# The residual x is added by TensorE behind the loop instead of by VectorE inside it

## The diff under test

GpSimd's copy of x, TensorE's transposes back and VectorE's base_of go. In the loop ScalarE writes base_sb = yb * H_post straight from PSUM, in eight instructions at slice 10 of the next step in place of one copy. xT is no longer overwritten: the tiles of y that come back from DRAM go to parts of wg, wu and bg, and all loads for the part behind the loop start after the last gate and up product. There, for every tile, TensorE starts the sum in PSUM with four products of xT's blocks with the identity and one product of the base. For the tiles 13 to 15, which VectorE mixes, it leaves that sum in PSUM, and VectorE's first write of each stream reads it from there.

```diff
--- before.py
+++ after.py
@@ -149,7 +149,6 @@
         prod = l1("prod", [P, 2, C1], F32)
         y1 = l1("y1", [P, 2, T1, D], F32)
         yT = l1("yT", [P, T1, KT, P], F32)
-        xc = l1("xc", [P, KT, C1], F32)
         ad = l1("ad", [P, B1, 2, FT * RANK], F16)
         bd = l1("bd", [P, G1, D], F16)
         ta_f = l1("ta_f", [P, T1 * 2 * 4, RANK], F32)
@@ -161,7 +160,6 @@
         base_sb = l1("base_sb", [P, T1, D], F32)
         term = l1("term", [P, TERMS, D], F32)
         xpre = l1("xpre", [P, T1, P], F32)
-        yb = l1("yb", [P, T1, P], F32)
         ssq = l1("ssq", [P, 2, T1], F32)
         sq_junk = l1("sq_junk", [P, T1, D], F16)
         ms = l1("ms", [P, T1], F32)
...
@@ -831,18 +829,23 @@
             group_of = [g for g, (first, end) in enumerate(GROUPS) for _ in range(first, end)]
             loaded = [sum(16 * (t < DIRECT) + 16 * (t < NT - T1) for t in range(*g)) for g in GROUPS]
 
+            def shelf(at):
+
+                w = (wg, wu, bg)[at // 10]
+                flat = w[:].rearrange("p g n -> p (g n)") if at >= 20 else w[:].rearrange("p h k f -> p (h k f)")
+                return flat[:, at % 10 * 2 * D:(at % 10 + 1) * 2 * D].bitcast(F32)
+
             def tail_y(t):
 
-                if t >= DIRECT:
-                    return y1[:, t // T1 % 2, t % T1, :]
-                return xT[:, t // 3, t % 3 * D:(t % 3 + 1) * D]
+                return y1[:, t // T1 % 2, t % T1, :] if t >= DIRECT else shelf(t)
 
             def tail_mix(t):
 
-                if t >= NT - T1:
-                    return base_sb[:, t % T1, :]
-                w, at = (wg, t) if t < 10 else (wu, t - 10)
-                return w[:].rearrange("p h k f -> p (h k f)")[:, at * 2 * D:(at + 1) * 2 * D].bitcast(F32)
+                return base_sb[:, t % T1, :] if t >= NT - T1 else shelf(DIRECT + t)
+
+            def late_sum(t):
+
+                return (p_gu[:, 0], p_gu[:, 1], p_m1)[t - EARLY - ACT_LATE]
 
             @block.sync
             def _(sp):
@@ -873,21 +876,15 @@
                         sp.dma_start(base_tok[(n * T1 + t) * P:(n * T1 + t + 1) * P, :],
                                      base_sb[:, t, :]).then_inc(base_kept, 16)
 
-                def load_y():
-
-                    sp.wait_ge(xc_up, N1 - 1)
-                    sp.wait_ge(x_hi, N1)
-                    sp.wait_ge(x_lo, N1)
+                def load_tail():
+
+                    sp.wait_ge(gu_ps, N1 * FT)
                     for p in range(2):
                         sp.wait_ge(y_kept[p], DIRECT // 2 * 16)
-                    for t in range(DIRECT):
-                        sp.dma_start(tail_y(t), y_tok[t * P:(t + 1) * P, :]).then_inc(tail_in[group_of[t]], 16)
-
-                def load_base():
-
-                    sp.wait_ge(gu_ps, N1 * FT)
                     sp.wait_ge(base_kept, (NT - T1) * 16)
                     for t in range(NT - T1):
+                        if t < DIRECT:
+                            sp.dma_start(tail_y(t), y_tok[t * P:(t + 1) * P, :]).then_inc(tail_in[group_of[t]], 16)
                         sp.dma_start(tail_mix(t), base_tok[t * P:(t + 1) * P, :]).then_inc(tail_in[group_of[t]], 16)
 
                 def tail_store(t, by, count):
@@ -901,11 +898,9 @@
                     gather_down(n)
                     if n + 1 < N1:
                         gather_bg(n + 1)
-                    else:
-                        load_y()
                     if n:
                         keep_base(n - 1)
-                load_base()
+                load_tail()
                 for t in kept[:EARLY]:
                     tail_store(t, mix_sb, t + 1)
                 for n in range(NT - EARLY):
@@ -931,32 +926,22 @@
                     pool.tensor_tensor(xs1[:, par, 1], xT[:, :, bass.ds(n * C1, C1)], xs1[:, par, 0],
                                        ALU.subtract).then_inc(x_lo, 1)
 
-                def keep_x(n):
-
-                    pool.tensor_copy(xc[:], xT[:, :, bass.ds(n * C1, C1)]).then_inc(xc_up, 1)
-
-                def step(n, par, first=False, second=False):
+                def step(n, par):
                     for f in range(FT):
                         m = rows_of(f)
-                        if f == 1 and not (first or second):
-                            pool.wait_ge(xb_ps, (n - 1) * T1)
                         pool.wait_ge(act_hi, n * FT + f + 1)
                         pool.tensor_tensor(acts[0:m, 1, f, :], prod[0:m, (par * FT + f) % 2, :], acts[0:m, 0, f, :],
                                            ALU.subtract).then_inc(act_lo, 1)
                         if f == 3:
                             x_low(n + 1, 1 - par)
-                        if f == 1 and not first:
-                            keep_x(n - 1)
 
                 pool.wait_ge(got_first_a, (G1 - SP_AG) * 32)
                 pool.wait_ge(got_first_b, (G1 - SP_BG) * 32)
-                step(0, 0, first=True)
-                step(1, 1, second=True)
+                step(0, 0)
+                step(1, 1)
                 with pool.Fori(1, N1 // 2) as s:
                     step(2 * s, 0)
                     step(2 * s + 1, 1)
-                pool.wait_ge(xb_ps, (N1 - 1) * T1)
-                keep_x(N1 - 1)
 
             @block.scalar
             def _(act):
@@ -1031,9 +1016,15 @@
                     nc.scalar.copy(xpre[:].rearrange("p t c -> p (t c)"), p_m2[:, 0:C1]).then_inc(xp_sb, 1)
 
                 def y_out(n):
+
                     act.wait_ge(yb_ps, n + 1)
-                    wait(act, base_up, n)
-                    nc.scalar.copy(yb[:].rearrange("p t c -> p (t c)"), p_m2[:, C1:2 * C1]).then_inc(yb_sb, 1)
+                    wait(act, base_kept, n * T1 * 16)
+                    for t in range(T1):
+                        for i in range(4):
+                            last = nc.scalar.activation(
+                                base_sb[:, t, i * P:(i + 1) * P], p_m2[:, C1 + t * P:C1 + (t + 1) * P], ACT.Identity,
+                                scale=hpp[:, t, 1, i:i + 1])
+                    last.then_inc(base_up, 1)
 
                 def step(n, par, first=False):
                     for f in range(FT):
@@ -1263,18 +1254,6 @@
                 def x_pre(m, par):
                     finish(pre_streams(m, par))
 
-                def base_of(m):
-
-                    dve.wait_ge(yb_sb, m + 1)
-                    dve.wait_ge(xb_ps, m * T1 + T1)
-                    wait(dve, base_kept, m * T1 * 16)
-                    for t, back in enumerate((p_m1, p_m2)):
-                        for i in range(4):
-                            last = nc.vector.scalar_tensor_tensor(
-                                base_sb[:, t, i * P:(i + 1) * P], yb[:, t, :], hpp[:, t, 1, i:i + 1],
-                                back[:, i * P:(i + 1) * P], ALU.mult, ALU.add)
-                    last.then_inc(base_up, 1)
-
                 def gated(group):
 
                     n = group[1] - group[0]
@@ -1287,19 +1266,21 @@
 
 
                     for t in tiles:
-                        y_t, mix_t = place(t)
+                        y_t, mix_t, begun = place(t)
+                        dve.wait_ge(xb_ps, t - EARLY - ACT_LATE + 1)
                         for k in range(4):
                             for i in range(4):
                                 o = mix_t[:, i * P:(i + 1) * P]
                                 ins = nc.vector.scalar_tensor_tensor(
-                                    o, y_t[:, k * P:(k + 1) * P], hg[:, t, 4 * i + k:4 * i + k + 1], o,
-                                    ALU.mult, ALU.add)
+                                    o, y_t[:, k * P:(k + 1) * P], hg[:, t, 4 * i + k:4 * i + k + 1],
+                                    o if k else begun[:, i * P:(i + 1) * P], ALU.mult, ALU.add)
                                 if k == 3 and i == 3:
                                     ins.then_inc(mixed, 1)
                                 yield ins if i == 3 and k < 3 else None
 
                 def in_tail(t):
-                    return tail_y(t), tail_mix(t)
+                    sums = late_sum(t)
+                    return tail_y(t), tail_mix(t), (sums[:] if t == NT - 1 else sums.rearrange("p w n -> p (w n)"))
 
                 def finish(turns):
 
@@ -1336,8 +1317,6 @@
                     for g, steps in enumerate(CHAIN_STEPS):
                         if n in steps:
                             advance((g,), CHAIN_DOWN[g][0])
-                    if n:
-                        base_of(n - 1)
                     dve.wait_ge(td_ps, n + 1)
                     wait(dve, td_hi, 2 * n)
                     nc.vector.tensor_tensor(
@@ -1376,7 +1355,6 @@
 
                 last = len(GROUPS) - 1
                 advance((last,), TAIL_BESIDE, pre_streams(N1 - 1, 1))
-                base_of(N1 - 1)
                 advance((last,), 2 * ROUNDS)
                 gated(GROUPS[last])
                 dve.wait_ge(tail_in[last], loaded[last])
@@ -1465,17 +1443,6 @@
```

(41 more changed lines are left out.)

## The computation

```python
# layer 0: x = x + ffn(lora(x));   layer 1:
y = down(silu(gate(x)) * up(x))                    # three LoRA products per sequence, [2048, 512]
y_norm = y * rsqrt(mean(y * y) + eps)
H_res  = (1 - g) * I + g * sinkhorn_log(y_norm @ W_res.T + H_res_base)   # 4x4 per token, 50 iterations
H_pre  = softmax(y_norm @ W_pre.T + ...);  H_post = softmax(y_norm @ W_post.T + ...)
streams = y.reshape(B, T, 4, 128)
yb      = einsum('btnc,btn->btc', streams, H_pre) @ W_branch
mixed   = einsum('btij,btjc->btic', H_res, streams) + einsum('btc,btn->btnc', yb, H_post)
out     = x + mixed.reshape(B, T, 512)
```

## The kernel as it stood

| | before |
|---|---|
| median of the timed runs | 722.38 us |
| profiled execution | 725.42 us |
| its span | 723.8 us |
| mean granted TensorE clock | 0.922 |
| PE / DVE / ACT / POOL busy share of the span | 85% / 65% / 40% / 25% |
| ScalarE's terms of 128x128 behind the loop (L1112), 192 of them | 57.3 us busy, 0.30 us each |
| TensorE between 677 us and 704 us | busy 0.26 us |
| ScalarE's copy of yb in step 7 (L1036) | 0.37 us |
| ScalarE's wait for the mean square behind step 7 (L1010) | 1.01 us |

### One profiled run, no edit

One profiled execution on the slowest core, in us unless ns is written; L12 is line 12 of the kernel. 1 busy time (PEld: TensorE's weight loads), 2 busy tenths in 40 slices (PEclk: granted clock), 3 DMA queues, 4 the chain that ended last, 5 costly groups with the idle time before them and its releaser, 6 DMA issues. The chain is left out here.

```text
span 723.8 us, 17172 instructions
## 1 busy us (share of the span) xinstructions
PE 615.2 (85%) x5346; PEld 432.4 (60%) x5346; DVE 469.6 (65%) x2325; ACT 291.9 (40%) x675; POOL 182.4 (25%) x219
## 2 busy tenths in 40 slices
PE   6993485718999999999998999998999998799408
PEld 2452143316968968968966977975986984443103
DVE  4843646203322432885884885896698699699996
ACT  2524545204325314414423324422432433699307
POOL 6436858710310410410410410310320320000000
PEclk9997697957999999999999999999999999699858
DMA  8698775562452263253253245245226263311102
GB/s 279 246 302 280 233 254 171 123 171 48 139 138 73 61 158 96 61 153 101 62 145 110 56 113 141 54 116 144 55 68 172 52 201 119 122 59 46 44 0 87
DMA packets 76260, 91.43 MB, mean 126 GB/s; under 512 B 46796, under 2 KB 54092, under 8 KB 76180
## 3 DMA queue, kind: packets, MB, share of 16 engines
q1 hardware_dynamic: 69332, 76.13, 37.0%
q0 software_dynamic: 3584, 9.02, 4.0%
q10 hardware_dynamic: 3264, 5.24, 2.4%
HBM read 72.47 MB, written 17.89 MB: 125 GB/s over the span
## 5 line engine op out<-in xcount | busy, mean ns | idle before, releaser
L944 POOL TENSOR_TENSOR acts<-prod,acts 128x256 f16<-128x256 f32 (+1 forms) x88 | 60.7, 693 | 355.9 <-ACT acts L998 355.8
L1484 PE MATMUL p_y<-wd,acts 128*128 128x512 f16 (+1 forms) x528 | 119.1, 379 | 0.0
L1226 DVE TENSOR_TENSOR hr<-hr,inv 128x48 f32<-128x48 f32 (+1 forms) x588 | 108.9, 225 | 0.0
L1424 PE MATMUL p_gu<-xs,wg 128*128 128x256 f16 (+1 forms) x768 | 96.8, 277 | 5.3 <-issue 5.3
L1225 DVE RECIPROCAL inv<-sums 128x12 f32<-128x12 f32 (+1 forms) x588 | 98.2, 209 | 0.0
L1223 DVE TENSOR_REDUCE sums<-hr 128x12 f32<-128x48 f32 (+1 forms) x588 | 97.3, 206 | 0.6
L1424 PE MATMUL p_gu<-xs,wu 128*128 128x256 f16 (+1 forms) x768 | 95.7, 275 | 0.0
L1317 DVE SCALAR_TENSOR_TENSOR prod<-p_gu,sil 128x256 f32<-128x256 f32 x64 | 27.2, 425 | 95.9 <-ACT sil L1043 92.3
L1424 PEld LDWEIGHTS p_gu<-xs,wg 128*128 128x128 f16 (+1 forms) x768 | 75.0, 102 | 15.4 <-issue 6.9
L1484 PEld LDWEIGHTS p_y<-wd,acts 128*128 128x128 f16 (+1 forms) x528 | 50.3, 98 | 55.2
L1567 PE MATMUL p_y<-term,ident 128*128 128x512 f32 x104 | 56.3, 661 | 31.5 <-ACT term L1112 31.0
(11 more groups left out here) (172 smaller groups left out, 876.4 us busy)
## 6 DMA issues: line engine op xcount, KB each, us to landing
bg<-b_tab SPq DMA_DIRECT2D x60, 344.0 KB, 4.8
ad<-a_tab SPq DMA_DIRECT2D x64, 88.0 KB, 2.4
ag<-a_tab SPq DMA_DIRECT2D x68, 64.0 KB, 2.3
xT<-in_xT SPq DMA_DIRECT2D x4, 1024.0 KB, 10.7
bd<-b_tab SPq DMA_DIRECT2D x64, 64.0 KB, 2.3
base_tok<-base_sb SPq DMA_DIRECT2D x14, 256.0 KB, 4.6
stage<-in_b1t SPq DMA_DIRECT2D x4, 816.0 KB, 9.3
b_tab<-tab_out SPq DMA_DIRECT2D x8, 408.0 KB, 4.1
```

Source lines behind the costliest of these rows:

```text
L944: pool.tensor_tensor(acts[0:m, 1, f, :], prod[0:m, (par * FT + f) % 2, :], acts[0:m, 0, f, :], ALU.subtract).then_inc(act_lo, 1)
L1226: yield nc.vector.tensor_tensor(h, h, inv[:, tiles].unsqueeze(3 if rows else 2).broadcast_to(shape), ALU.mult)
L1424: nc.tensor.matmul(slot[0:m, tab, :], w[:, sw, i, f * P:f * P + m], xs1[:, par, sx, i, :], start=(k == 0 and i == 0), stop=(k == 2 and i = ...
L1484: nc.tensor.matmul(p_y[:, t, :], acts[0:m, sx, i, t * P:(t + 1) * P], wd[0:m, sw, i, :], start=(i == 0 and k == 0), stop=False)
```

## Expected

TensorE was taken to bound the loop and VectorE's rounds the part behind it: 722.4 - 7.0 - 2.2 + 2.1 = 715.3 us, less 0.5 at the end of step 7, gives 714.8 us, range 710.5 to 719.5.

## Measured

Change in run time: -0.76%.

After the change the kernel takes 717.25 us (median of 9 runs, 715.71 to 721.16), before it 722.40 us (median of 9). The ratio is 0.9924 with a 95% interval of 0.9900 to 0.9947: 0.76% faster. The profiled execution took 718.95 us, its span is 717.3 us and the mean granted clock 0.926.

What follows compares the result with a forecast made beforehand.

Steps and rivals of the forecast that it cites:

- TensorE's time in the loop: Inside the loop: eight fewer float32 transposes a step, 0.5 us a group, 1.0 us a step, 7 us in all.
- ScalarE's eight writes: In the loop: 2 us more work for ScalarE, last cast moved by about 0.5 us, within its slack, costing nothing.
- The end of step 7: At the loop's end, where VectorE was 1 us late for the mean square: may give 0.5 us more gain.
- VectorE's chain behind the loop: In VectorE's rounds for the last six tiles: its eight writes of base_sb leave the chain, 2.2 us less.
- The four products with x for tiles 11 and 12: Behind the loop, where TensorE runs without a gap: 1.06 us more for each tile, 2.1 us for both.

## Looking back

### Why the prediction was nearly right, and what its sum left out

The prediction was 714.8 us with a range of 710.5 to 719.5; the kernel took 717.25 us. The place and the kind of every term came out. The gain is 5.15 us where 7.6 were forecast, and the likeliest outcome, with a chance of 0.54, was a gain of over 1%: it is 0.76%, which had 0.39.

**The main cause.** TensorE bounds the eight steps, and eight float32 transposes less in each of the steps 1 to 7 shorten a step from 54.92 to 54.02 us, 6.3 us in all. With the transposes put back into the new kernel, nothing else changed, its steps were 54.92 us again and it took 721.16 us, beside 723.18 us for the old kernel on the same chip. With the transposes alone taken out of the old kernel its steps were 54.02 us too. Of the 6.3 us the loop of the profiled pair kept 5.58, mostly because its two jumps back cost 7.2 us in the new kernel and 6.3 us in the old one, and the part behind the loop brings 1.9 us net. The change is worth 5.15 us by the medians, and 9.3 us (718.34 to 709.03) with the loop written out in both kernels.

**TensorE's time in the loop: right in kind, 0.7 us too high, and the jumps were left out.** The prediction took 0.5 us for each group of four transposes, between the 0.43 us from start to start and the 0.60 us of its own duration, and so 7 us. From start to start they cost 0.43 and 0.48 us, 0.90 us a step, and 6.3 us. The larger omission was to multiply one step by seven. It took a step to be 56.5 us long; a step without a jump is 54.92 us, and seven steps take 391.68 us, 7.2 us more than seven such steps. Steps 4 and 6 begin with a jump. There TensorE stands still until the code has come, for 2.3 and 2.4 us in the old kernel and 2.7 and 2.8 in the new one, and in some executions the clock falls from 2.4 to 1.2 GHz for 3.4 us afterwards (1 of 4 jumps in the profiles with the transposes, 7 of 10 without). Together the two jumps cost 5.2 us on the mean of two profiles with transposes and 7.9 us on the mean of five without; that the transposes make the difference is a tendency of these few profiles and not shown. With no jumps 6.2 us appear in the loop (385.28 to 379.11 us from the first y to that of step 7).

At all 14 jumps the first product followed the start of a 16 KB transfer of code by 2.75 to 2.99 us, and this transfer starts later where data fills the queues: in the old kernel 1.24 and 1.41 us after the jump, in the new one 1.77 and 1.95. The Trainium skill says under "Instruction fetch mechanics" in "Runtime: NRT & Kernel Launch" that code is prefetched only in sequence, and that a taken branch whose target is not at hand forces a fetch before execution goes on. The traces agree: 2.0 to 3.4 us of idle time at every jump, and none between the same two steps once the loop is written out.

**ScalarE's eight writes cost nothing in the loop: right.** The prediction let the last cast of the activations slip by 0.5 us, within the slack. The writes took 2.15 us (from 589.98 us in step 7), the last cast went out right behind them at 591.99, and the products that need it started at 596.12; against the start of the down product the cast was 0.2 us later than before. With VectorE doing the writes in the loop, the steps were 54.02 us as well and the ratio to the old kernel 0.9921 against 0.9924.

**The end of step 7: right in kind, 1.0 us where 0.5 was counted.** The prediction saw VectorE 1 us late there. In the old kernel VectorE finished its rounds at 615.6 us, after y was there, and ScalarE waited 1.01 us for the mean square. VectorE's base writes are gone from that step, it is done in time, and that wait no longer shows: from y of step 7 to the first term it is 11.61 instead of 12.59 us. With the transposes alone taken out of the old kernel that stage stayed at 12.6 us, and TensorE waited 1.30 us for VectorE in step 7.

**VectorE's chain behind the loop: right.** The eight writes of base_sb were to leave the chain of rounds for the last six tiles, 2.2 us, with TensorE's new sums hidden in its idle time. So it was: TensorE still stood idle for 18.6 us before the last gates' first term, and from the first term to the last gates it is 78.18 instead of 80.14 us, 1.96 less. What the sum didn't name is a condition of it: the writes must go to an engine that is early. With VectorE doing all the writes, the last ones came so late that TensorE stood still for 25.9 us and the kernel took 728.79 us, slower than before the change.

**The four products with x for tiles 11 and 12: right place, half the size.** 2.1 us were predicted, 1.04 measured (20.71 instead of 19.67 us from the last gates to the end). Four products cost 0.89 us and not 1.06, so two tiles cost 1.79 us; and 0.75 us came back because TensorE reached tile 11's sum at 7.11 us behind the gates instead of 7.86. It starts that stretch at half clock in both kernels, and in the new one the full clock returned 5.5 us behind the gates instead of 7.0, which is worth half of the difference. That is luck of the execution, and it accounts for the numbers: with these products the stretch was 20.31, 20.68, 20.71 and 21.01 us in four profiles in which the full clock came 4.7, 5.4, 5.5 and 6.1 us behind the gates (transposes put back, loop written out, the change itself, VectorE writing in the loop). With the products left out for these two tiles it was 19.25 us, and there ScalarE's terms were the bound: so little can be won below the 19.67 us of the old kernel.

**The sum.** Predicted: -7.0 - 0.5 - 2.2 + 2.1 = -7.6 us. The stages of the two profiles add up to -7.48 us, close to it by a partly lucky balance of 1.4 us too much in the loop against 1.1 us too much cost at the end; the two terms between them were 0.5 us too low and 0.2 us too high. The medians give 5.15 us. The two jumps of the profiled executions explain 1.8 us of that difference if the means above are the rule: the old kernel's cost 6.3 us there against a mean of 5.2, the new one's 7.2 against 7.9. The first stage alone scatters by 3.4 us over nine profiles, too much to say more.

**What stays open.** That the transfers push the fetch of code back was read from the order of events and not isolated; whether a later start of these transfers would give the lost time back was not tried. With the loop written out ScalarE and GpSimd lose their jumps too, so that test is not of TensorE's jump alone; what speaks for TensorE's is that its idle time stood at the jump, with no wait for another engine, and went. Nor do the profiles tell why the clock falls behind some jumps and not behind others: idle times of 2.22 us were followed by it and 2.97 us were not.

### What to carry to other kernels

Price work taken from the bounding engine from start to start of its neighbours, and multiply it by the steps only after looking at the joints between them: a loop's jump back has a cost of its own, and a shorter step may move it into the busy time of the transfers. When a write is moved to another engine, list who waits for it in a fixed order; the last eight writes were free on an engine that came early and cost some 10 us on one that came late (719.09 against 728.79 us). And when one engine catches up with another at the end, only the part down to the other's pace can be won.

### What the runs showed of the hardware

- A jump back costs TensorE 2.0 to 3.4 us of idle time here, 14 jumps in seven profiles; 2.75 to 2.99 us pass from the start of the 16 KB transfer of code to the first product.
- After such a jump the granted clock was half for 3.4 us in 8 of 14 cases, which costs 1.7 us; idle times between 2.22 and 3.35 us came before it, and between 1.95 and 2.97 us where the clock held.
- A float32 transpose of 128x128 takes 0.11 us from start to start at the full clock; a float32 product of 128 columns takes two instructions and 0.22 us.
